# A kernel for a recommender tower: where the gather queue stops for its own landings

## The chip, the cores and the metric

The kernel runs on one core of one Trainium2 chip. The metric is device time in microseconds (us) of one execution. The engines are TensorE (PE in the profile, with PEld for its weight loads), VectorE (DVE), ScalarE (ACT), GpSimd (POOL), and SyncE (SP), which here only issues DMAs.

## The reference

```python
# ids: (2048, 32); 32 tables of 1000, 1250, 12500 or 125000 rows of 16 floats; dense_ctx: (2048, 16)
e = jnp.stack([tbl_f[ids[:, f]] for f in range(32)], axis=1)      # (2048, 32, 16)
z = jnp.sum(e[:, row, :] * e[:, col, :], axis=2)                  # all 496 pairs of fields, (2048, 496)
h = jnp.concatenate([z, dense_ctx], axis=1)                       # (2048, 512)
h = jnp.maximum(h @ W_top1 + b_top1, 0.0)                         # 512 -> 512
h = jnp.maximum(h @ W_top2 + b_top2, 0.0)                         # 512 -> 256
y = h @ W_top3                                                    # 256 -> 1
```

## The kernel before, in words

The batch of 2048 rows is cut into 16 tiles of 128 rows (tile 0 to tile 15, `TILES`). For each tile the kernel needs 32 embedding rows for each of its 128 samples.

The 17 fields with small tables (`SMALL`) are looked up on TensorE: their tables stand in SBUF, ScalarE makes `distance` and `onehot` from the ids that SyncE has brought in as `gids` (`load_gids`, 544 KB for each tile), and VectorE picks the right candidate out of the bank (`pick`, L489).

The 15 fields with large tables are gathered from HBM by GpSimd: one indirect DMA for a field and a tile (L387), 128 rows of 64 bytes, into its own place in `emb`. `emb` has room for all 16 tiles, so a gather never waits for its destination. The 15 gathers of a tile are issued in order, in three groups of 7, 5 and 3 (`GROUPS`). Gather number k of the program is place k % 15 of tile k // 15; there are 240. Each counts 16 on the semaphore `landed[g][t % 2]` of its group and its tile's parity (in the last tile on `last_landed`). From tile 2 on, GpSimd waits ahead of each group until VectorE has finished that group's products of two tiles before (`made`).

VectorE multiplies the pairs: the small fields with each other (`small_products`, L499), then, when a group has landed, the group with all fields before it (`group_with_before`, L508) and the fields inside the group (`circle`, L517, and L527). It sums the last part of the pairs itself (`sum_pairs`, L536); the first 384 pairs are summed and turned by TensorE (`sum_chunk`, L682), the rest only turned (`turn`, L689). The layers (`layer1` L709, `layer2` L720, `layer3` L727) run on TensorE on pairs of tiles, between the look-ups of the tiles ahead. Tile 15 has an end of its own (L822, L845, L853).

The program of each engine is written out by hand; tiles 2 to 13 are a loop of two tiles on TensorE, VectorE and ScalarE, while GpSimd's and SyncE's are unrolled.

Two places deal with the end of a "row", which is what the kernel calls the 15 gathers of a tile. After the last gather of each tile but the last, GpSimd waits until it has landed. And SyncE, ahead of the `gids` of a tile, waits in `wait_for_row` for the end of the row four tiles before it, from tile 4 on. The same point of SyncE's program also waits until ScalarE has read the old ids (`distance_made`) and, one DMA earlier, until TensorE has turned the last chunk of an earlier tile (`summed`).

Of the kernel before, what the change touches and what calls it, by code (L numbers as in the profile page):

```python
# [6 lines left out]
B, F, D = 2048, 32, 16  # L7
N_DENSE, H1, H2 = 16, 512, 256
N_PAIRS = F * (F - 1) // 2
TILES = B // P  # L10
# [18 lines left out]
S = len(SMALL)  # L29
# [21 lines left out]


GROUPS = [7, 5, 3]
N_GATHERS = (TILES - 1) * (F - S)
GROUP_AT = [S + sum(GROUPS[:g]) for g in range(len(GROUPS) + 1)]

ROW_FROM = 3
ROW_ENDS = [k for k in range(N_GATHERS) if k % (F - S) in (F - S - 1,)]

SHIFTS = (S - 1) // 2  # L60
CIRCLES = [(GROUPS[0] - 1) // 2, (GROUPS[1] - 1) // 2, 0]
# [55 lines left out]
def dlrm_tower(nc, dense, ids, small_ids, ids_dram, tables, w1, b1, w2, b2, w3, out):  # L117
    with ExitStack() as ctx:
# [3 lines left out]
        def sem(name):  # L122
            return ctx.enter_context(nc.semaphore(name))
# [93 lines left out]
        landed = [[sem(f"landed{g}_{i}") for i in range(2)] for g in range(len(GROUPS))]  # L217
# [38 lines left out]
        GROUP_STEPS = [GROUP0_STEP, GROUP1_STEP, BANK_STEP]  # L256
        STEPS = 7

        def landings(t, g, i):
            return 16 * (t // 2 * GROUPS[g] + i + 1)  # L260

        COPIES = 3
        LAST_TILE = TILES - 1

# [4 lines left out]
        def steps_done(t, step):  # L269
            return STEPS * t + step + 1  # L270
# [5 lines left out]
        def chunks_done(t, c):  # L276
            return CHUNKS * t + c + 1
# [11 lines left out]
        def stretches_done(t, k):  # L289
            return len(STRETCHES) * (t - 1) + k + 1  # L290
# [3 lines left out]
        def load_tables(eng, r, skip=0, count=None):  # L294
            first, n = ROUNDS[r]
            for i in range(first + skip, first + (count or n)):
                rows = tables[SMALL[i]].rearrange("(p x) d -> p (x d)", x=CANDS[i])
                at = slice(CAND_AT[i] * D, CAND_AT[i + 1] * D)
                eng.dma_start(tab[0:EVEN, at], rows[0:EVEN, :]).then_inc(tab_loaded[r], 16)  # L299
                eng.dma_start(tab[EVEN:ROWS, at], rows[EVEN:ROWS, :]).then_inc(tab_loaded[r], 16)  # L300

        @block.sync
        def _(sp):
            sp.dma_start(ids_flat[:], small_ids.rearrange("f (p n) -> p f n", n=SUB)).then_inc(flat_loaded, 16)
            load_tables(sp, 0)

            def load_gids(t):
                sp.dma_start(gids[:, t % 2, :], scratch[t * S * P:(t + 1) * S * P].rearrange("(o x) -> o x", o=1)
                             .to_broadcast([P, S * P])).then_inc(gids_loaded[t % 2], 16)

            def load_dense(t):
                sp.dma_start(z_last[:, t % 2, N_SUMS:N_SUMS + N_DENSE], dense_v[:, t, :]
                             ).then_inc(dense_loaded[t % 2], 16)

            def wait_for_row(gather):

                end = min((k for k in ROW_ENDS if k >= gather), default=None)
                if gather >= 0 and end is not None:
                    tile, place = end // (F - S), end % (F - S) + S
                    g = max(g for g in range(len(GROUPS)) if GROUP_AT[g] <= place)  # L320
                    sp.wait_ge(landed[g][tile % 2], landings(tile, g, place - GROUP_AT[g]))

            sp.wait_ge(groups_steps, 4)
            sp.dma_start(scratch.rearrange("(p x) -> p x", p=P), groups_f16[:].rearrange("p f n -> p (f n)")
                         ).then_inc(groups_stored, 16)
            load_tables(sp, 2)
            load_tables(sp, 4, 0, 2)
            sp.wait_ge(groups_stored, 16)
            load_gids(0)
            load_tables(sp, 4, 2)  # L330
            load_tables(sp, 5)
            load_gids(1)
            load_dense(0)
            load_dense(1)
            sp.dma_start(w1_sb[:], w1.rearrange("(c p) n -> p c n", p=P)).then_inc(w_loaded, 16)
            sp.dma_start(w2_sb[:], w2.rearrange("(c p) n -> p c n", p=P)).then_inc(w_loaded, 16)
            sp.dma_start(w3_sb[:], w3).then_inc(w_loaded, 16)
            sp.dma_start(b1_sb[:], b1).then_inc(w_loaded, 16)
            sp.dma_start(b2_sb[:], b2).then_inc(w_loaded, 16)
            sp.wait_ge(first_onehot, 1)  # L340
            load_gids(2)
            for t in range(2, TILES):

                if t + 1 < TILES:
                    sp.wait_ge(distance_made, stretches_done(t - 1, len(STRETCHES) - 1))
                    wait_for_row((t - 3) * (F - S) + ROW_FROM)
                    load_gids(t + 1)
                sp.wait_ge(summed, chunks_done(t - 2, CHUNKS - 1))
                load_dense(t)

            out_row = out.rearrange("b o -> o b")
            sp.wait_ge(y_copied, LAST_UNIT + 1)
            sp.dma_start(out_row[:, 0:LAST_TILE * P], y[:, 0:LAST_TILE * P]).then_inc(stored, 16)
            sp.wait_ge(y_copied, LAST_UNIT + 2)
            sp.dma_start(out_row[:, LAST_TILE * P:B], y[:, LAST_TILE * P:B]).then_inc(stored, 16)
            sp.wait_ge(stored, 32)

        @block.gpsimd
        def _(pool):
            nc.gpsimd.iota(row_int[:], pattern=[[1, 1]], base=0, channel_multiplier=1).then_inc(iotas_made, 1)  # L360
            nc.gpsimd.iota(cand_int[:], pattern=[[1, SLOTS]], base=0, channel_multiplier=0).then_inc(iotas_made, 1)
            nc.gpsimd.iota(field_int[:], pattern=[[1, TENS], [0, SLOTS]], base=0, channel_multiplier=0
                           ).then_inc(iotas_made, 1)
            nc.gpsimd.iota(place_int[:], pattern=[[1, TENS * SLOTS]], base=0, channel_multiplier=0
                           ).then_inc(iotas_made, 1)
            nc.gpsimd.memset(ident[:], 0.0).then_inc(ident_zeroed, 1)
            pool.wait_ge(ident_zeroed, 1)
            nc.gpsimd.affine_select(out=ident[:], in_=ident[:], compare_op=ALU.not_equal, fill=1.0, base=0,
                                    pattern=[[-1, P]], channel_multiplier=1).then_inc(ident_ready, 1)

            pool.wait_ge(first_ids_loaded, 16)
            for t in range(TILES):
                if t == 1:
                    pool.wait_ge(ids_loaded, 16)
                for g, n in enumerate(GROUPS):
                    if t >= 2:

                        pool.wait_ge(made, steps_done(t - 2, GROUP_STEPS[g]))
                    for i in range(n):
                        f = FIELDS[GROUP_AT[g] + i]  # L380
                        at = (PLACES[g] + i) * D
                        done = landed[g][t % 2]
                        if t == LAST_TILE:
                            for k, (group, first, count) in enumerate(LAST_PIECES):
                                if group == g and first <= i < first + count:
                                    done = last_landed[k]
                        nc.gpsimd.indirect_dma_start(  # L387
                            emb[:, t, at:at + D], None, tables[f],
                            bass.IndirectOffsetOnAxis(ap=idx[:, t, f:f + 1], axis=0)
                        ).then_inc(done, 16)  # L390
                        if t * (F - S) + GROUP_AT[g] + i - S in ROW_ENDS:
                            pool.wait_ge(done, landings(t, g, i))

        @block.vector
        def _(dve):
# [698 lines left out]
```

## Time and profile before

| what | value |
|---|---|
| time, median of 3 | 338.55 us (337.84 to 341.89) |
| profiled execution | 340.16 us |
| its span, first to last instruction | 338.4 us |
| PE busy | 276.4 us (82%), 2208 instructions |
| DVE busy | 246.8 us (73%) |
| POOL busy | 228.3 us (67%), 250 instructions |
| ACT busy | 138.0 us (41%) |
| granted TensorE clock, mean | 0.96 |

Busy shares are means over the whole span. The profiled execution lies 1.8 us above its own span and 1.6 us above the median of the timed runs. GpSimd's busy time counts only the time in which an instruction runs, not the steps between two of them. For some of the gathers the trace has no landing time.

### The profile page before, as it was taken

To read this page: it belongs to the slowest core of one execution; us is meant where nothing else is said; L and a number is where in the kernel's file an instruction comes from. 1 tells how busy PE (TensorE), PEld (TensorE's weight loads), DVE (VectorE), ACT (ScalarE), POOL (GpSimd) and SP (SyncE) were. 2 spreads that over 40 slices of the span, in tenths; PEclk is the share of its full clock that TensorE was granted. 3 is DMA by queue.
4 is the path that set the end of the run, shared out by engine and by line. 5 is a ranking of instruction groups with operands and counts; after the bars stand their busy time and mean duration, and the time that the engine had idled before them with its cause. 6 is when DMAs were issued, how large, how long until landed. Compare 5 with 4: busy or idle time off the path is not lost.

```text
span 338.4 us, 6271 instructions
## 1 busy us (share of the span) xinstructions
PE 276.4 (82%) x2208; PEld 237.9 (70%) x2208; DVE 246.8 (73%) x326; ACT 138.0 (41%) x262; POOL 228.3 (67%) x250
## 2 busy tenths in 40 slices
PE   0557977899989876996879888797869987699897
PEld 0246966789878855895669776676748876589695
DVE  7699899588878679496666948667595766849371
ACT  2984655236353526243252623335262242212322
POOL 6747757677676766767677676767767676776740
PEclk9997999599999999899989999999997999989999
DMA  6690020202020202002020020202012000000000
GB/s 150 188 324 16 7 75 9 74 6 76 6 73 6 74 7 70 9 6 73 5 74 7 7 72 6 75 6 73 7 13 66 5 8 7 9 6 8 7 7 2
DMA packets 19035, 14.50 MB, mean 43 GB/s; under 512 B 9727, under 2 KB 16461, under 8 KB 19022
## 3 DMA queue, kind: packets, MB, share of 16 engines
q1 hardware_dynamic: 10284, 11.69, 10.9%
q0 software_dynamic: 7680, 1.98, 6.0%
q10 hardware_dynamic: 1058, 0.66, 0.7%
q8 instruction: 7, 0.11, 0.1%
q14 instruction: 6, 0.05, 0.0%
HBM read 14.24 MB, written 0.08 MB: 42 GB/s over the span
## 4 chain that ended last, share of the span: by engine, by line
POOL 46%; issue 19%; PE 12%; DMA 11%; DVE 7%; ACT 3%; SPq 1%; DVEq 0%; POOLq 0%; ACTq 0%
POOL emb L387 46%; DMA emb<-tbl,idx 10%; PE bank L709 3%; PE bank L682 3%; DVE emb L489 2%; PE bank L720 2%; DVE prod L499 1%; PE bank L822 1%; PE bank L664 1%; DMA tab<-tbl 1%; ACT bank L867 1%; DVE mask L457 1%; DVE prod L508 1%; SPq L299 1%; ACT parts L871 1%
## 5 line engine op out<-in xcount | busy, mean ns | idle before, releaser
L387 POOL DMA_INDIRECT emb<-tbl,idx x240 | 227.0, 946 | 97.3 <-issue 67.7
L508 DVE TENSOR_TENSOR prod<-emb,bank 128x1904 f32<-128x1904 f32 (+5 forms) x51 | 94.4, 1853 | 66.8 <-DMA emb<-tbl,idx 66.8
L682 PE MATMUL bank<-ident,prod 128*128 128x128 f32 x768 | 97.4, 281 | 0.0
L682 PEld LDWEIGHTS bank<-ident,prod 128*128 128x128 f32 x768 | 92.8, 196 | 1.1 <-issue 0.2
L664 PE MATMUL bank<-parts,onehot 125*128 125x160 bf16 (+1 forms) x816 | 71.9, 235 | 0.0
L664 PEld LDWEIGHTS bank<-parts,onehot 125*128 125x128 bf16 x816 | 62.0, 101 | 10.1 <-issue 0.5
L709 PE MATMUL bank<-zT,w_sb 128*128 128x256 f32 (+1 forms) x256 | 63.0, 394 | 0.7 <-ACT zT L924 0.7
L659 PE MATMUL bank<-far_ten,named_ten 100*128 100x480 bf16 (+1 forms) x64 | 23.1, 360 | 41.1 <-DVE emb L489 33.5
L709 PEld LDWEIGHTS bank<-zT,w_sb 128*128 128x128 f32 x256 | 48.4, 208 | 6.6 <-ACT zT L924 0.9
L489 DVE TENSOR_REDUCE emb<-bank 128x480 f32 (+5 forms) x96 | 52.0, 581 | 1.4 <-PE bank L664 1.2
L659 PEld LDWEIGHTS bank<-far_ten,named_ten 100*128 (+1 forms) x64 | 6.5, 101 | 50.6 <-issue 28.1
L917 ACT COPY bank<-emb 128x112 f32 (+3 forms) x32 | 7.8, 243 | 83.9 <-DVE prod L508 83.9
L499 DVE TENSOR_TENSOR prod<-bank,emb 128x2176 f32<-128x2176 f32 x16 | 38.6, 2414 | 1.2 <-ACT bank L910 1.2
L536 DVE TENSOR_REDUCE z_last<-prod 128x22 f32<-128x352 f32 (+3 forms) x32 | 34.8, 1086 | 2.2
L896 ACT ACTIVATE onehot<-distance,one 125x1152 bf16<-125x1152 bf16 (+1 forms) x30 | 35.9, 1199 | 0.0
L930 ACT ACTIVATE h1T<-bank,b_sb 128x256 f32<-128x256 f32 (+1 forms) x32 | 14.6, 457 | 51.8 <-PE bank L709 51.8
L886 ACT ACTIVATE distance<-gids,minus_row 125x1152 bf16<-125x1152 f16 (+1 forms) x30 | 34.4, 1194 | 0.3
L720 PE MATMUL bank<-h1T,w_sb 128*128 128x256 f32 (+1 forms) x128 | 28.3, 366 | 0.0
L720 PEld LDWEIGHTS bank<-h1T,w_sb 128*128 128x128 f32 x128 | 22.2, 191 | 2.2
L517 DVE TENSOR_TENSOR prod<-bank,emb 128x336 f32<-128x336 f32 (+1 forms) x32 | 13.1, 410 | 7.3 <-ACT emb L919 6.4
L659 PE MATMUL bank<-far_eight,named_eight 70*128 70x512 bf16 (+1 forms) x32 | 11.3, 354 | 6.7 <-DVE emb L489 6.7
L924 ACT COPY zT<-bank 128x512 f32<-128x512 f32 x15 | 8.6, 573 | 5.3 <-PE bank L689 5.3
(72 smaller groups left out, 118.6 us busy)
## 6 DMA issues: line engine op xcount, KB each, us to landing
gids<-small_ids_f SPq DMA_DIRECT2D x16, 544.0 KB, 3.8
emb<-tbl,idx POOLq DMA_INDIRECT x240, 2.3
w_sb<-w SPq DMA_DIRECT2D x1, 1024.0 KB, 6.5
w_sb<-w SPq DMA_DIRECT2D x1, 512.0 KB, 6.7
tab<-tbl SPq DMA_DIRECT2D x7, 56.0 KB
tab<-tbl SPq DMA_DIRECT2D x5, 70.0 KB
tab<-tbl ACTq DMA_DIRECT2D x5, 70.0 KB
z_last<-dense SPq DMA_DIRECT2D x16, 8.0 KB, 1.6
```

Of the source, the lines that this page charges most:

```text
L387: nc.gpsimd.indirect_dma_start(emb[:, t, at:at + D], None, tables[f], bass.IndirectOffsetOnAxis(ap=idx[:, t, f:f + 1], axis=0)).then_inc(d ...
L489: nc.vector.tensor_reduce(emb_at(t, SMALL_PLACE + first, n).rearrange("p a x -> p (a x)"), bank[:, from_bank, 0:width_of(r)].rearrange("p ...
L499: nc.vector.tensor_tensor(prod[:, 0:PAIR_AT[1] * D].rearrange("p (k x) -> p k x", k=SHIFTS), strided(bank[:, E_BANK, 0:S * D], [[0, SHIFTS ...
L508: return nc.vector.tensor_tensor(prod[:, at * D:(at + n * a) * D].rearrange("p (j i d) -> p j i d", j=n, d=D), strided(emb_at(t, PLACES[g] ...
L536: nc.vector.tensor_reduce(z_last[:, place, first - SUM_AT:end - SUM_AT], prod[:, first * D:end * D].rearrange("p (a d) -> p a d", d=D), AX ...
L659: nc.tensor.matmul(bank[:, to_bank, 0:n * w], named[0:rows, bass.ts(t, P)], far[0:rows, field * w:(field + n) * w], start=True, stop=False)
L664: mm = nc.tensor.matmul(look, onehot[:, place, i, :], parts[:, k, CAND_AT[i] * D:CAND_AT[i + 1] * D], start=False, stop=(i == first + n - ...
L682: mm = nc.tensor.matmul(bank[:, Z_BANK + place, c * P:(c + 1) * P], v[:, d, :], ident[:], start=(d == 0), stop=(d == D - 1), is_transpose= ...
L709: mm = nc.tensor.matmul(bank[:, H1_BANK + n % 2, 0:cols], w1_sb[:, c, n * P:(n + 1) * P], z_of(c, half), start=(c == 0), stop=(c == CHUNKS ...
L720: mm = nc.tensor.matmul(bank[:, H2_BANK, m * cols:(m + 1) * cols], w2_sb[:, c, m * P:(m + 1) * P], h1T[:, c, 0:cols], start=(c == 0), stop ...
L886: nc.scalar.activation(distance[:, first * P:(first + n) * P].rearrange("p (f j n) -> p f j n", f=n, n=SUB), gids[0:ROWS, place, :].rearra ...
L896: nc.scalar.activation(onehot[:, place, first:first + n, :].rearrange("p f b -> p (f b)"), distance[:, first * P:(first + n) * P], ACT.Rel ...
```

## The change

The stop on GpSimd is moved from the end of each tile to every sixth gather: it waits after gather k when k % 6 is 5, in every tile but the last. There were 15 such stops (k = 14, 29, ..., 224); now there are 37 (k = 5, 11, ..., 221). As 6 and 15 have a common multiple of 30, the pattern repeats with two tiles: an even tile has stops after places 5 and 11, an odd tile after places 2, 8 and 14. SyncE's `wait_for_row` is taken away. The gathers, their order, their semaphores and all other engines are as before.

```diff
-N_GATHERS = (TILES - 1) * (F - S)
-ROW_FROM = 3
-ROW_ENDS = [k for k in range(N_GATHERS) if k % (F - S) in (F - S - 1,)]
+RUN = 6
...
-            def wait_for_row(gather):
-
-                end = min((k for k in ROW_ENDS if k >= gather), default=None)
-                if gather >= 0 and end is not None:
-                    tile, place = end // (F - S), end % (F - S) + S
-                    g = max(g for g in range(len(GROUPS)) if GROUP_AT[g] <= place)
-                    sp.wait_ge(landed[g][tile % 2], landings(tile, g, place - GROUP_AT[g]))
...
                     sp.wait_ge(distance_made, stretches_done(t - 1, len(STRETCHES) - 1))
-                    wait_for_row((t - 3) * (F - S) + ROW_FROM)
                     load_gids(t + 1)
...
-                        if t * (F - S) + GROUP_AT[g] + i - S in ROW_ENDS:
-                            pool.wait_ge(done, landings(t, g, i))
+                        place = GROUP_AT[g] + i - S
+                        if t < LAST_TILE and (t * (F - S) + place) % RUN == RUN - 1:
+                            pool.wait_ge(done, 16 * (t // 2 * n + i + 1))
```

GpSimd before, tiles 2 and 3. A row is one gather, or several that follow without a wait (x6); in brackets stand the semaphores that the first of them waits for, `made` for the products of two tiles before and `landed...` for the stop.

```order
L387 DMA emb<-tbl,idx 128x16 [waits made,landed2_1]
L387 DMA emb<-tbl,idx 128x16 x6
L387 DMA emb<-tbl,idx 128x16 [waits made]
L387 DMA emb<-tbl,idx 128x16 x4
L387 DMA emb<-tbl,idx 128x16 [waits made]
L387 DMA emb<-tbl,idx 128x16 x2
L387 DMA emb<-tbl,idx 128x16 [waits made,landed2_0]
L387 DMA emb<-tbl,idx 128x16 x6
```

GpSimd in the changed kernel, from the start of tile 2 to the first gathers of tile 3 (L387 has become L373).

```order
L373 DMA emb<-tbl,idx 128x16 [waits made,landed2_1]
L373 DMA emb<-tbl,idx 128x16 x5
L373 DMA emb<-tbl,idx 128x16 [waits landed0_0]
L373 DMA emb<-tbl,idx 128x16 [waits made]
L373 DMA emb<-tbl,idx 128x16 x4
L373 DMA emb<-tbl,idx 128x16 [waits made,landed1_0]
L373 DMA emb<-tbl,idx 128x16 x2
L373 DMA emb<-tbl,idx 128x16 [waits made]
L373 DMA emb<-tbl,idx 128x16 x2
L373 DMA emb<-tbl,idx 128x16 [waits landed0_1]
```

The stop at the end of tile 2 (landed2_0) is gone, and three others have come: after place 5 (landed0_0) and place 11 (landed1_0) of tile 2, and after place 2 of tile 3 (landed0_1).

SyncE in the loop, before: the last waits ahead of `gids` of two tiles.

```order
L308 DMA gids<-small_ids_f 128x2176 [waits landed2_0,distance_made]
L312 DMA z_last<-dense 128x16 [waits summed]
L308 DMA gids<-small_ids_f 128x2176 [waits landed2_1,distance_made]
L312 DMA z_last<-dense 128x16 [waits summed]
L308 DMA gids<-small_ids_f 128x2176 [waits landed2_0,distance_made]
```

And in the changed kernel (L308 has become L303).

```order
L303 DMA gids<-small_ids_f 128x2176 [waits distance_made]
L307 DMA z_last<-dense 128x16 [waits summed]
L303 DMA gids<-small_ids_f 128x2176 [waits distance_made]
L307 DMA z_last<-dense 128x16 [waits summed]
L303 DMA gids<-small_ids_f 128x2176 [waits distance_made]
```

The waits on `landed...` are gone and the order of the DMAs is the same.

## Rows read from the trace of the kernel before

**Rows 1.** The chain of work that ended last, shares of the span by engine.
```profile
POOL 46%; issue 19%; PE 12%; DMA 11%; DVE 7%; ACT 3%; SPq 1%; DVEq 0%; POOLq 0%; ACTq 0%
```

**Rows 2.** Waits of the whole run: in total us, times, longest.
```profile
DVE prod L508 <- DMA emb<-tbl,idx: 66.8, 26, 4.0
...
POOL emb L387 <- DMA emb<-tbl,idx: 28.0, 15, 4.3
```

**Rows 3.** The same view, from 60 to 290 us alone.
```profile
POOL emb L387 <- DMA emb<-tbl,idx: 19.2, 12, 1.7
```

**Rows 4.** Timeline of POOL around a tile's end: start, duration, idle time before.
```profile
125.12 0.94 POOL L387 DMA_INDIRECT emb<-tbl,idx  x1 [0.30 <-issue]
127.63 0.94 POOL L387 DMA_INDIRECT emb<-tbl,idx  x1 [1.56 <-DMA emb<-tbl,idx]
128.88 0.95 POOL L387 DMA_INDIRECT emb<-tbl,idx  x1 [0.30 <-issue]
```

**Rows 5.** Two tiles of the loop: busy time and instructions of each engine.
```profile
187.78:227.80 40.02, 33.22 (x277) 28.34 (x275) 28.55 (x33) 16.02 (x30) 28.33 (x31) 1.00 0.15 35
```

**Rows 6.** Timeline of POOL in the first 50 us.
```profile
9.44 0.95 POOL L387 DMA_INDIRECT emb<-tbl,idx  x1 [0.30 <-issue]
...
18.19 0.94 POOL L387 DMA_INDIRECT emb<-tbl,idx  x1 [0.30 <-issue]
...
20.69 0.95 POOL L387 DMA_INDIRECT emb<-tbl,idx  x1 [0.30 <-issue]
25.92 1.03 POOL L387 DMA_INDIRECT emb<-tbl,idx  x1 [4.28 <-DMA emb<-tbl,idx]
...
43.51 0.94 POOL L387 DMA_INDIRECT emb<-tbl,idx  x1 [0.31 <-issue]
47.39 0.94 POOL L387 DMA_INDIRECT emb<-tbl,idx  x1 [2.94 <-DMA emb<-tbl,idx]
```

**Rows 7.** Two single gathers at the start (18.19 and 20.69 us): issue to landing.
```profile
DMA to landing us min/median/max: 5.8/5.8/5.8
...
DMA to landing us min/median/max: 5.0/5.0/5.0
```

**Rows 8.** Stretches of 3 us at the start: last three numbers clock, DMA share, GB/s.
```profile
9.00:12.00 3.00, 3.00 (x11) 1.20 (x10) 1.89 (x3) 2.97 (x7) 2.08 (x4) 1.00 0.58 175
...
18.00:21.00 3.00, 3.00 (x40) 2.52 (x39) 3.00 (x7) 2.48 (x5) 2.20 (x3) 1.00 1.01 343
```

**Rows 9.** Timeline: a `gids` load; last gather of tile 7, and the load after it.
```profile
113.70 0.38 SPq L308 DMA_DIRECT2D gids<-small_ids_f  x1
...
165.26 0.95 POOL L387 DMA_INDIRECT emb<-tbl,idx  x1 [0.31 <-issue]
...
172.35 0.38 SPq L308 DMA_DIRECT2D gids<-small_ids_f  x1
```

**Rows 10.** Gathers at 81.19, 113.86 and 115.11 us: issue to landing.
```profile
DMA to landing us min/median/max: 3.7/3.7/3.7
...
DMA to landing us min/median/max: 3.3/3.3/3.3
...
DMA to landing us min/median/max: 2.6/2.6/2.6
```

**Rows 11.** Timeline of the end.
```profile
294.46 0.31 PE L659 MATMUL bank<-far_ten,named_ten 100*128 100x320 bf16 x1 [2.42 <-DVE emb L489]
...
325.45 0.95 POOL L387 DMA_INDIRECT emb<-tbl,idx  x1 [0.30 <-issue]
...
329.14 1.17 DVE L536 TENSOR_REDUCE z_last<-prod 128x61 f32<-128x976 f32 x1
...
332.04 0.27 PE L689 MATMUL bank<-ident,z_last 128*128 128x128 f32 x1
```

**Rows 12.** DMA issues: median us from issue to landing.
```profile
emb<-tbl,idx POOLq DMA_INDIRECT x240, 2.3
...
gids<-small_ids_f SPq DMA_DIRECT2D x16, 544.0 KB, 3.8
```

More of the change, by code:

```diff
@@ L257, in dlrm_tower @@
         STEPS = 7
-        def landings(t, g, i):
-            return 16 * (t // 2 * GROUPS[g] + i + 1)
         COPIES = 3
```

## The prediction, made before the changed kernel ran

> **What bounds the kernel now.** I read the chain that ended last first. GpSimd holds 46% of it, "issue" 19% and DMA 11% [rows 1]: these three are the gathers, the steps between them, and their landings. Then the waits: VectorE waits 66.8 us in 26 places for a gather to land [rows 2], about twice in each tile. So VectorE is fed by the gathers, and not the other way about. The reverse wait, GpSimd held up by `made`, is not among the rows of waits with a time that counts, so GpSimd runs on its own clock from the first gather to the last.
>
> That clock is simple. One gather starts 1.25 us after the one before it, 0.95 us of instruction and 0.30 us of step; at a tile's end the next gather starts 2.51 us after the last, as the landing has to come first [rows 4]. In 60 to 290 us the 12 stops have 19.2 us of idle time ahead of them [rows 3], 1.60 each, in place of the ordinary 0.30. **One stop costs 1.30 us.** A tile is then 15 x 1.25 + 1.30 = 20.05 us, two tiles 40.1, and the stretch of two tiles is 40.02 us long [rows 5]. In it TensorE is busy 33.22 us and VectorE 28.55 [rows 5]. The 82% of TensorE on the page is a mean with a start and an end in it, where it works off a backlog; in the loop it has some 7 us of room in each pair of tiles. GpSimd's issue is the bound.
>
> The last part is different. TensorE waits 2.42 us at 294.46 [rows 11], and from there to 332 us it has work nearly all the time. The last sums of VectorE end at 329.14 + 1.17 = 330.31, but TensorE turns them only at 332.04 [rows 11]: at the very end the gathers have 1.7 us of room.
>
> **The stops, in the loop.** Nothing else on GpSimd changes: the 240 gathers stay, so 240 x 1.25 stays. The 15 stops become 37. Queued behind each new stop are the next gathers, and behind them VectorE's products, which wait for the landings already [rows 2]; so a stop's price goes into every later product. From k = 30 (the start of tile 2) to k = 209 (the end of tile 13) there are stops at k = 35, 41, ..., 203, which is 29, where before there were 11 (44, 59, ..., 194). That is 18 more x 1.30 = **23.4 us**. A stop can't be much cheaper than 1.30: the gather has to land, and its median landing is 2.3 us [rows 12], which with the 0.2 to 0.3 us from a landing to the next start (2.51 - 2.3; I take 0.25) is 2.55 in place of 1.25. With the rounding of these rows a stop is 1.2 to 1.4, so 21.6 to 25.2 us.
>
> The Trainium skill, page "DMA: Bandwidth & Descriptors", section "Anatomy of one DMA — SWDGE (gpsimd) path", puts the fixed cost of such a DMA at about 2.0 us, nearly all of it completion latency. By that figure a stop would be an estimated 2.0 + 0.25 - 1.25 = 1.0 us, and the 18 stops 18 us; the rows have 1.30 for the same thing, so the rows stand.
>
> **The start.** Here a stop costs something else, since tables and weights are coming in. Before, the first stop is at 20.69: next start 25.92, which is 3.98 over the ordinary 1.25; the second at 43.51, next start 47.39, 2.63 over [rows 6]. New first stop: k = 5, issued at 9.44 [rows 6], where the trace shows no landing. The nearest are 5.8 us at 18.19 and 5.0 at 20.69 [rows 7], with a DMA share of 1.01 about them, against 0.58 at 9 to 12 us [rows 8]; the other end is a quiet 2.3. I take 3.5, as the queues are half full, and the next start is 9.44 + 3.5 + 0.25 = 13.2 (2.5 late; 1.3 to 4.8). Second stop: k = 11, issued at 13.2 + 5 x 1.25 = 19.45, in the thick of the weights. Landings there come at 18.19 + 5.8 = 24.0 to 20.69 + 5.0 = 25.7, whenever they were issued, so I take 24.5; k = 12 starts at 24.75, k = 15 at 28.5. Before it was 25.92: **2.6 late** (2.0 to 3.8), as the old stop at k = 14 is gone. The stops at k = 17 and 23 add 1.3 each. The stop at k = 29 is there in both, but now comes some 5 us later and after the burst that made it 2.63: -1.3. Sum at k = 30: 2.6 + 2.6 - 1.3 = **3.9 us** (2.5 to 6.5). It is not hidden, though VectorE does not wait for gathers this early: GpSimd isn't held by VectorE there, so its lateness stays to the end.
>
> **The `gids` loads.** `wait_for_row` costs nothing now: the load at 172.35 comes 7.1 us after the last gather of tile 7 [rows 9], that gather has landed 4.8 us before, and what SyncE waits for is TensorE's turn. Taking the wait away saves nothing and lets nothing start sooner; priced at 0, and bounded by 0 and 0. But the loads meet the stops in a new way. A gather issued 0.16 us after a `gids` load (113.86 against 113.70) lands in 3.3 us, the next one, 1.4 after, in 2.6; the longest in the loop is 3.7 [rows 9, 10]. Before, no stop was near: the load comes 7.1 us after a stop. Now, after the stop at the end of an odd tile, place 5 of the even tile is issued 2.55 + 5 x 1.25 = 8.8 us after place 14, and it is a stop. That is 1.7 us behind the load: I take the 2.6, 0.3 over, in some five tiles (4 to 12): **1.5 us**. The ends are 0 and 5 x 1.4 = 7. After an even tile the stop at place 2 comes 3.75 us after place 14 and the one at place 8 12.55 us after it, both clear of the load (3.8 us long [rows 12]).
>
> **The end.** Counted from k = 209, TensorE's backlog runs to 332 us as before. The new stops at k = 215 and 221 move the last gather by 2.6 - 1.3 = 1.3 us against k = 209 (the old stop at 224 is gone), and it has 1.7 us of room [rows 11]. Cost 0 (0 to 1.3).
>
> **Sum.** 3.9 + 23.4 + 1.5 + 0 = 28.8 us. The span of 338.4 becomes 367.2, the profiled execution 340.16 + 28.8 = 369.0. The median of the timed runs was 1.6 below the profiled execution; on it, 338.55 + 28.8 = 367.4, which I give as **367.5 us**, 8.5% slower.
>
> **Rival 1: stops hit by the loads.** The even tiles' stop at place 5 slides onto the `gids` load, and so do those of odd tiles at place 8 if SyncE's load comes late. A landing of 3.7 in place of 2.3 is 1.4; in ten tiles 14 in place of 1.5: 380 us at the worst, 374 if only the even tiles are hit (7 for 1.5). For it: the loads and gathers share the DMA engines, and 3.3 to 3.7 was seen. Against it: the 7.1 us from a tile's end to the load are a chain of VectorE and TensorE work that the change doesn't touch, and the delay has gone down to 0.3 by 1.4 us.
>
> **Rival 2: part of it is hidden.** TensorE is 82% busy, and if its work and VectorE's were the true bound, with the gathers ahead, the stops would cost only what is over. Deciding point: the gathers would have to be ahead of VectorE, and VectorE's 66.8 us of waits for them [rows 2] say they aren't. If half is hidden: 353 us.
>
> **Rival 3, not slower: a shorter queue makes each gather cheaper.** If the 1.25 us of a gather held time spent on a queue filled by the ones before it, stops every six would keep it shallow. It decides from 28.8 / 240 = 0.12 us for each gather; with 0.12 the time is 338.5 again, with more it is below. Against it: the first gather after a stop takes 0.94 us and is followed at 1.25 like the last one before the stop [rows 4]. There is no slope in the tile.
>
> **How the numbers follow.** Forecast 0.78 (362 to 373: stops 21.6 to 25.2, start 2.5 to 6.5, loads 0 to 4, end 0 to 1.3, and some 1 us of the runs' own spread), rival 1 0.12, rival 2 0.08, rival 3 0.02. The range takes in the forecast and the lower part of rival 1: 362 to 375. This kernel's runs spread by 1%, so 2% (6.8 us, at 331.8 and 345.3) is about what a measurement can tell from no change. Slower by over 2%: forecast, rival 1 and nearly all of rival 2, 0.97; same 0.02, faster 0.01.
>
> **What the profile after would show.** The wait of POOL for its own gathers 37 times, some 28.0 + 22 x 1.6 = 63 us and up to 7 more; steps of 1.25 between gathers as before; two tiles of the loop in 2 x 15 x 1.25 + 5 x 1.30 = 44.0 us; k = 30 at about 51.3 (47.39 before) and the last gather near 325.5 + 30 = 355.5; TensorE's and VectorE's busy time unchanged, their waits longer. I would be wrong if gathers start less than 1.25 us apart, if `made` holds GpSimd, if stops in even tiles last 2.5 us and more, or if the end no longer fits into TensorE's backlog.

## The result and the profile after

| | before | after |
|---|---|---|
| median | 339.08 us (10 runs, 337.84 to 342.02) | 371.58 us (10 runs, 369.88 to 373.62) |
| ratio | | 1.0943 (95% interval 1.0896 to 1.099) |
| span of the profiled execution | 338.4 us | 370.8 us |
| POOL, DVE, PE busy | 228.3, 246.8, 276.4 us | 228.1, 248.2, 291.7 us |

The change made the kernel 9.4% slower, 32.5 us; the two spans lie 32.4 apart. The forecast was 367.5 us, 28.8 more than before, in a range of 362 to 375. Of the four runs of the first kernel with fewer matmuls below, two, its profiled one among them, are more than 1.5% above its fastest and are left out of its ratio.

The chain that ended last, by engine, and then the waits (in total us, times, longest), answer to [rows 1, 2]:

```profile
POOL 47%; issue 24%; DMA 16%; PE 11%; DVE 1%; ACT 1%; DVEq 0%; POOLq 0%; ACTq 0%
```
```profile
DVE prod L495 <- DMA emb<-tbl,idx: 105.0, 37, 5.3
POOL emb L373 <- DMA emb<-tbl,idx: 68.5, 37, 4.1
```

POOL's share of the chain hardly moved, but the landings in it went from 11% to 16% and "issue" from 19% to 24%. VectorE has nearly left it (7% to 1%), and TensorE's share is about the same (12% and 11%). GpSimd now stops 37 times for its own landings, 68.5 us in all where it was 28.0, and VectorE waits 105.0 us for gathers where it was 66.8. POOL's busy time did not change: the whole loss is idle time between gathers.

The timeline of POOL at the first two stops (k = 5 at 9.43 and k = 11 at 20.73 us) and the first gather of tile 2, start, duration and idle time before, answers to [rows 6]:

```profile
9.43 0.94 POOL L373 DMA_INDIRECT emb<-tbl,idx  x1 [0.30 <-issue]
...
14.48 0.95 POOL L373 DMA_INDIRECT emb<-tbl,idx  x1 [4.11 <-DMA emb<-tbl,idx]
...
20.73 0.94 POOL L373 DMA_INDIRECT emb<-tbl,idx  x1 [0.30 <-issue]
25.53 0.94 POOL L373 DMA_INDIRECT emb<-tbl,idx  x1 [3.85 <-DMA emb<-tbl,idx]
...
52.65 0.94 POOL L373 DMA_INDIRECT emb<-tbl,idx  x1 [1.68 <-DMA emb<-tbl,idx]
```

The stop at k = 5 takes 5.05 us to the next gather, the one at k = 11 4.80. Tile 2 begins at 52.65, where it was 47.39: the start is 5.3 us late. In the seven other kernels below that have the same stops up to k = 29 it begins between 52.40 and 53.43, so 5.0 to 6.0 us late.

In the loop, timelines of POOL, SP and TensorE's turn (L676) around the stop after place 5 of an even tile: tile 2, tile 10 and tile 12.

```profile
58.89 0.95 POOL L373 DMA_INDIRECT emb<-tbl,idx  x1 [0.30 <-issue]
59.25 0.43 SPq L303 DMA_DIRECT2D gids<-small_ids_f  x1
63.47 0.95 POOL L373 DMA_INDIRECT emb<-tbl,idx  x1 [3.63 <-DMA emb<-tbl,idx]
...
234.80 0.27 PE L676 MATMUL bank<-ident,z_last 128*128 128x128 f32 x1
235.48 0.43 SPq L303 DMA_DIRECT2D gids<-small_ids_f  x1
237.21 0.94 POOL L373 DMA_INDIRECT emb<-tbl,idx  x1 [0.30 <-issue]
239.75 0.94 POOL L373 DMA_INDIRECT emb<-tbl,idx  x1 [1.60 <-DMA emb<-tbl,idx]
...
279.95 0.27 PE L676 MATMUL bank<-ident,z_last 128*128 128x128 f32 x1
280.63 0.43 SPq L303 DMA_DIRECT2D gids<-small_ids_f  x1
281.23 0.95 POOL L373 DMA_INDIRECT emb<-tbl,idx  x1 [0.30 <-issue]
285.02 0.94 POOL L373 DMA_INDIRECT emb<-tbl,idx  x1 [2.84 <-DMA emb<-tbl,idx]
```

Read the distance from the load to the gather that is waited for. In tile 10 the gather is issued 1.73 us after the load and the stop is an ordinary one, 2.54 us. In tile 12 it is 0.60 after the load and takes 3.79; in tile 2 it is just ahead of the load (0.36) and takes 4.58. The same stop of tiles 4, 6 and 8, 1.55 to 1.78 us behind its load, takes 2.66, 2.95 and 2.77.

Why the load came late in tile 12 is a second reading. The windows from the last gather of the odd tile to the load give busy time and instructions of each engine, then the granted TensorE clock:

```profile
228.40:235.48 7.08, 4.91 (x41) 3.56 (x41) 6.92 (x10) 4.05 (x9) 4.55 (x5) 1.00 0.07 6
272.44:280.63 8.19, 6.28 (x41) 4.17 (x41) 8.03 (x10) 4.17 (x9) 5.36 (x6) 0.79 0.06 6
```

The same 41 matmuls took 4.91 us at a granted clock of 1.00 (2.4 GHz all through) and 6.28 at 0.79 (partly at 1.2 GHz), and the turn, with SyncE's load behind it, came 1.1 us later. In all profiled executions with every sixth gather's stops in the loop, or with the even tiles' stop moved to place 4 or 7, the load of an even tile from 4 to 12 comes 7.0 to 7.2 us after the odd tile's last gather where this window has a clock of 1.00, and 7.8 to 9.3 us where it has 0.82 or less.

The end, of before (first row) and of after (the others):

```profile
285.39 0.94 POOL L387 DMA_INDIRECT emb<-tbl,idx  x1 [0.30 <-issue]
```
```profile
317.64 0.95 POOL L373 DMA_INDIRECT emb<-tbl,idx  x1 [0.30 <-issue]
...
359.03 0.94 POOL L373 DMA_INDIRECT emb<-tbl,idx  x1 [0.30 <-issue]
...
363.18 1.17 DVE L523 TENSOR_REDUCE z_last<-prod 128x61 f32<-128x976 f32 x1
364.41 0.33 PE L676 MATMUL bank<-ident,z_last 128*128 128x128 f32 x1
```

From the last gather of tile 13 to the end of the span it was 338.4 - 285.39 = 53.0 us and is 370.8 - 317.64 = 53.2: the end costs nothing. But VectorE's last sums now end at 364.35 and the turn is at 364.41, so the 1.7 us of room [rows 11] is used up.

The change by stretches, from these rows: start 5.3, tiles 2 to 13 27.0 (265.0 against 238.0 us from k = 30 to k = 209), end 0.1; together 32.4.

### The profile page after: what moved, and what is told of

The parts are those of the page before. It is cut to its first block, busy times and chain, and to the rows that moved or that the text cites. A ratio compares the mean times of both kernels' runs of the same rounds, so it can differ in the third digit from the quotient of the medians.

```text
span 370.8 us, 6258 instructions
## 1 busy us (share of the span) xinstructions
PE 291.7 (79%) x2208; PEld 248.2 (67%) x2208; DVE 248.2 (67%) x326; ACT 137.2 (37%) x262; POOL 228.1 (62%) x250
## 4 chain that ended last, share of the span: by engine, by line
POOL 47%; issue 24%; DMA 16%; PE 11%; DVE 1%; ACT 1%; DVEq 0%; POOLq 0%; ACTq 0%
POOL emb L373 47%; DMA emb<-tbl,idx 15%; PE bank L696 3%; PE bank L669 3%; PE bank L707 1%; PE bank L809 1%; DVE prod L486 1%; PE bank L651 1%; DMA idx<-ids 1%; PE bank L832 1%; PE bank L714 0%; DVE emb L476 0%; ACT h2T L922 0%; PE bank L646 0%; ACT zT L911 0%
## 5 line engine op out<-in xcount | busy, mean ns | idle before, releaser
L373 POOL DMA_INDIRECT emb<-tbl,idx x240 | 226.9, 945 | 131.1 <-DMA emb<-tbl,idx 68.5
L495 DVE TENSOR_TENSOR prod<-emb,bank 128x1904 f32<-128x1904 f32 (+5 forms) x51 | 94.6, 1855 | 105.0 <-DMA emb<-tbl,idx 105.0
L669 PE MATMUL bank<-ident,prod 128*128 128x128 f32 x768 | 103.9, 293 | 0.0
L669 PEld LDWEIGHTS bank<-ident,prod 128*128 128x128 f32 x768 | 99.2, 199 | 1.4 <-issue 0.6
L651 PE MATMUL bank<-parts,onehot 125*128 125x160 bf16 (+1 forms) x816 | 75.3, 241 | 0.0
L651 PEld LDWEIGHTS bank<-parts,onehot 125*128 125x128 bf16 x816 | 64.7, 104 | 9.9 <-issue 0.7
L646 PE MATMUL bank<-far_ten,named_ten 100*128 100x480 bf16 (+1 forms) x64 | 24.3, 380 | 58.4 <-DVE emb L476 52.7
L707 PE MATMUL bank<-h1T,w_sb 128*128 128x256 f32 (+1 forms) x128 | 29.1, 373 | 0.0
L917 ACT ACTIVATE h1T<-bank,b_sb 128x256 f32<-128x256 f32 (+1 forms) x32 | 14.5, 452 | 36.6 <-PE bank L696 36.6
L707 PEld LDWEIGHTS bank<-h1T,w_sb 128*128 128x128 f32 x128 | 23.1, 199 | 2.4
L897 ACT COPY bank<-emb 128x272 f32 (+1 forms) x16 | 6.2, 388 | 20.7 <-DVE prod L495 20.4
```

Source lines behind the costliest of these rows:

```text
L373: nc.gpsimd.indirect_dma_start(emb[:, t, at:at + D], None, tables[f], bass.IndirectOffsetOnAxis(ap=idx[:, t, f:f + 1], axis=0)).then_inc(d ...
L495: return nc.vector.tensor_tensor(prod[:, at * D:(at + n * a) * D].rearrange("p (j i d) -> p j i d", j=n, d=D), strided(emb_at(t, PLACES[g] ...
L646: nc.tensor.matmul(bank[:, to_bank, 0:n * w], named[0:rows, bass.ts(t, P)], far[0:rows, field * w:(field + n) * w], start=True, stop=False)
L651: mm = nc.tensor.matmul(look, onehot[:, place, i, :], parts[:, k, CAND_AT[i] * D:CAND_AT[i + 1] * D], start=False, stop=(i == first + n - ...
L669: mm = nc.tensor.matmul(bank[:, Z_BANK + place, c * P:(c + 1) * P], v[:, d, :], ident[:], start=(d == 0), stop=(d == D - 1), is_transpose= ...
L707: mm = nc.tensor.matmul(bank[:, H2_BANK, m * cols:(m + 1) * cols], w2_sb[:, c, m * P:(m + 1) * P], h1T[:, c, 0:cols], start=(c == 0), stop ...
```

## The experiments

All kernels below are the changed kernel with the edit that is shown. `RUN` has become `STOPS`, the list of the gathers with a stop, and the condition ahead of the wait asks if the gather is in it; where no other list is shown, it is that of the changed kernel. `wait_for_row` is gone in all. The theory: GpSimd's issue is the bound, a stop costs what its landing takes beyond the ordinary step, and what a landing takes depends on the load it meets. The rivals: SyncE's missing wait, an engine that hides part, a cheaper gather when the queue is short.

### The stops of before, without SyncE's wait

```diff
-RUN = 6
+STOPS = [k for k in range(225) if k % 15 == 14]
```

> The changed kernel with the 15 stops of before (after the last gather of each tile), so that only SyncE's wait_for_row is missing against before. Theory (a stop costs its landing, 1.30 us in the loop, and wait_for_row nothing): 339.1 us as before, within 1. Rival (the missing wait lets gids loads run into gathers and so carries part of the 32.5 us): 342 us or more.

Measured: 340.23 us (12 runs), ratio to before 1.0018 (0.9996 to 1.0041). `wait_for_row` is worth nothing that shows (the interval ends at 0.4%, 1.4 us), so the 32.5 us are GpSimd's stops.

### The new stops at the start alone, and in the loop alone

```diff
+STOPS = [5, 11, 17, 23, 29] + [k for k in range(30, 225) if k % 15 == 14]   # start alone
+STOPS = [14, 29] + [k for k in range(30, 225) if k % 6 == 5]                # loop alone
```

> Stops as in the changed kernel up to gather 29 (k = 5, 11, 17, 23, 29), and from tile 2 on those of before (end of each tile). Theory (GpSimd is never held by another engine, so lateness at the start stays to the end): 339.1 + 5.3, the lateness that the changed kernel has at k = 30, is 344.4 us. Rival (VectorE and TensorE still have their own backlog here, which hides it): 339 to 341 us.

Measured: 345.66 us, ratio 1.0196 (1.0143 to 1.0249), so 6.3 us more than the kernel before, measured beside it (339.4). Its tile 2 begins at 53.15 us, 5.8 later than before. A delay at the start is not hidden.

> Stops as in before up to gather 29 (k = 14, 29), and from tile 2 on every sixth as in the changed kernel. Theory: 371.6 - 5.3 for the start, and another 2 less as the stop at k = 35 no longer meets the gids load: 364.3 us. Rival (the start is hidden): 370 to 372 us.

Measured: 368.0 us, ratio 1.0822 (1.0766 to 1.0878). The start came back (tile 2 begins at 47.49, as before), the 2 us of the load did not. SP and POOL in its timeline, the stop after place 11 of tile 2, the gather at 62.70:

```profile
60.57 0.43 SPq L303 DMA_DIRECT2D gids<-small_ids_f  x1
...
62.70 0.94 POOL L373 DMA_INDIRECT emb<-tbl,idx  x1 [0.30 <-issue]
67.04 0.94 POOL L373 DMA_INDIRECT emb<-tbl,idx  x1 [3.39 <-DMA emb<-tbl,idx]
```

The stop at k = 35 is cheap here (2.72 us), but this one takes 4.34, though its gather is issued 2.13 us behind the load: the distance to the load is not the whole rule. What else it met is told at the end of the next part. The stop after place 8 of tile 3, 1.84 us behind a load, takes 3.35.

The two parts are 6.3 and 28.6 us over before, 34.9 together, where the whole change is 32.5; the intervals are 1.8 us wide on either side, and the loads that happen to be met differ.

### Twice the stops

```diff
+STOPS = [k for k in range(225) if k % 3 == 2]
```

> Stops after every third gather: 75 in place of 37. Theory: 38 more at 1.30 is 49.4 us; no stop then stands near a gids load (-4), and the start has two more in the burst of tables and weights (+3): 418 to 422 us. Rival (a shorter queue makes each gather cheaper, so the price of a stop falls with their number): under 405 us, and steps between gathers under 1.25 us.

Measured: 422.26 us (2 runs), ratio 1.2418 (1.2347 to 1.249). Waits, and a piece of POOL's timeline in the loop:

```profile
POOL emb L373 <- DMA emb<-tbl,idx: 130.7, 74, 5.2
```
```profile
202.53 0.95 POOL L373 DMA_INDIRECT emb<-tbl,idx  x1 [0.30 <-issue]
205.16 0.94 POOL L373 DMA_INDIRECT emb<-tbl,idx  x1 [1.68 <-DMA emb<-tbl,idx]
206.41 0.94 POOL L373 DMA_INDIRECT emb<-tbl,idx  x1 [0.31 <-issue]
```

The gather after a stop is followed at 1.25 us as ever. A queue that never holds more than three gathers does not make one cheaper, so the rival that would have ended on the other side is out.

### No stops

```diff
+STOPS = []
```

> No stop at all and no wait_for_row. Theory: the last gather is issued at 3 + 239 x 1.25 = 302 us in place of 325, and as TensorE has 33 to 34 us of work in what are then 37.5 us for two tiles, nearly all of it comes through: 339.1 - 21 = 318 us, up to 324 if TensorE's backlog at the start or the end takes some of it. Rival (stops keep the DMA queue short, and without them steps between gathers or landings grow): 335 us or more.

Measured: 318.19 us (6 runs), ratio 0.9372 (0.9338 to 0.9407): **6.3% faster than before**, and the fastest of all kernels here. Its timeline's last gather, and the waits:

```profile
301.63 0.94 POOL L373 DMA_INDIRECT emb<-tbl,idx  x1 [0.30 <-issue]
```
```profile
POOL emb L373 <- issue: 70.1, 230, 0.3
DVE prod L495 <- DMA emb<-tbl,idx: 30.8, 16, 2.9
```

All 239 steps but the first are 1.25 us, and GpSimd has no wait for a landing at all. It is no longer the bound alone: TensorE and VectorE, 12% and 7% of the chain that ended last before, now have 35% and 13% of it.

```profile
PE 35%; POOL 30%; issue 14%; DVE 13%; ACT 4%; DMA 2%; SPq 1%; DVEq 1%; ACTq 0%
```

From k = 30 to k = 209 it takes 223.5 us; before, with 11 stops, 238.0; every third, with 59 stops, 302.2. That is 14.5 / 11 = 1.32 and 78.7 / 59 = 1.33 us for a stop: one price, from 11 stops to 59. So a stop without a load in its way costs what the forecast used.

### The stop moved towards the load and away from it

```diff
+STOPS = [k for k in range(225) if (k % 6 == 5 and k % 30 != 5) or (k >= 30 and k % 30 == 7) or k == 5]
```

In the second kernel the 7 is a 4. Both have 37 stops.

> The changed kernel, but from tile 2 on the stop of the even tiles stands after place 7 in place of place 5: the same 37 stops, and the gather that is waited for is issued 4 us after the gids load, not 1 to 2 us. Theory (the loads that meet a stop cost 4.0 us in all, the stops at k = 35, 65, 95, 125 and 185 having steps of 4.58, 2.66, 2.95, 2.77 and 3.79 against 2.55): 367.6 us. Rival (the number of stops alone decides): 371.6 us.

> The changed kernel, but from tile 2 on the stop of the even tiles stands after place 4 in place of place 5: the same 37 stops, and the gather that is waited for is issued some 0.4 us after the gids load. Theory: in tiles 4 to 12 the step is 3.6 to 3.9 us, five times 1.2 more than a quiet one, in place of the 1.9 in all that place 5 pays there; in tile 2 the stop comes ahead of the load and saves 2. That is 6 - 1.9 - 2, so 373 to 375 us, and 6 to 7 us above the kernel with place 7. Rival (the number of stops alone decides): 371.6 us.

Measured: place 7 371.11 us, ratio 1.0917 (1.088 to 1.0954); place 4 372.74 us, ratio 1.098 (1.0934 to 1.1026); the place of the change, 5, 1.0943 (1.0896 to 1.099). The order is the expected one, the sizes are not, and the intervals overlap: in the medians this is inconclusive. In the profiled executions place 7 is the shorter: from k = 30 to k = 209 it takes 261.8 us, the changed kernel 265.0. But that is one execution of each, the fastest of six (369.68) against one 1.0 above its median (372.6). 261.8 - 238.0 = 23.8 us for 18 more stops, again 1.32 each. Place 4 takes 264.9, with long steps in two tiles only. Timeline of POOL and SP in one of these, tile 12:

```profile
279.20 0.43 SPq L303 DMA_DIRECT2D gids<-small_ids_f  x1
279.63 0.94 POOL L373 DMA_INDIRECT emb<-tbl,idx  x1 [0.30 <-issue]
283.52 0.94 POOL L373 DMA_INDIRECT emb<-tbl,idx  x1 [2.94 <-DMA emb<-tbl,idx]
```

In the tiles 6, 8 and 10 its loads came 8.6 to 8.7 us after the odd tile's last gather, 1.0 to 1.1 behind the gather that is waited for, and met nothing (steps of 2.54 to 2.67). The granted clock of these three windows is 0.80, and 1.00 in tiles 4 and 12, whose loads come after 7.0 and 7.1 us and are met. With place 7 it is 0.80 in tiles 6 to 12, whose loads come after 8.4 us. So the tiles in which a load comes late differ from kernel to kernel, and one profiled execution does not give the number for the others. That the place of the stop decides it is not shown.

### Less work for TensorE

```diff
-                    for k in range(PARTS):
+                    for k in range(2):
                         mm = nc.tensor.matmul(look, onehot[:, place, i, :],
...
```

> The changed kernel without the third of the three bf16 parts in the look-ups of the small fields: 272 of 816 matmuls are left out, a third of 75.3 us of TensorE's busy time, and the embeddings of the small fields have fewer digits. Theory (gather issue is the bound, TensorE only in the last 50 us): GpSimd's times as in the changed kernel, 371.6 less 1 to 3 us at the end. Rival (TensorE, 79% busy, is the bound for a part of the loop): 360 us or less.

Measured: 377.15 us (4 runs, 372.23 to 378.47), ratio 1.1017 (1.0938 to 1.1095). Neither theory expected more than the changed kernel's 1.0943 (1.0896 to 1.099), but the intervals overlap, and by this run alone it isn't clear that the kernel with 272 matmuls fewer is slower. Its profiled execution gave an idea: in all five even tiles from 4 to 12 the stop after place 5 takes 4.03, 3.93, 4.21, 3.92 and 3.78 us, and the loads come 8.3 to 9.3 us after the odd tile's last gather, not 7.1. In the changed kernel tile 12 alone was like that. From this came a theory with a test: the loss is not in TensorE's path, but in the stop that meets the load. For the test the stop of the even tiles stands after place 7, with the matmuls left out as above, and the kernel with place 5 is measured once more beside it.

```diff
+STOPS = [k for k in range(225) if (k % 6 == 5 and k % 30 != 5) or (k >= 30 and k % 30 == 7) or k == 5]
```

> The kernel without the third bf16 part of the look-ups (272 matmuls left out, fewer digits in the small fields), with the stops of the even tiles after place 7 in place of place 5. It was 377 us with place 5: GpSimd's even stops took 3.8 to 4.2 us as the gids load came 8.3 to 9.3 us after the odd tile's last gather, not 7.1. Theory (a later load, as TensorE turns later, met the stop, and nothing else made it slow): stops of 2.55 again, 53.0 + 261.8 + 53.6 us up to the end, 370 us. Rival (TensorE's lower clock, 0.887 in the mean, costs by itself): 375 us or more.

> The same with place 5, once more beside it (272 matmuls of the look-ups left out). Theory: 378 us when the loads meet the stops and 372 when they don't, a median of 374 to 378. Rival: as the one with place 7.

Measured side by side: place 7 370.91 us, ratio 1.092 (1.0873 to 1.0968); place 5 378.45 us (6 runs, 376.07 to 380.8), ratio 1.1147 (1.1093 to 1.1201). The intervals are apart, and that of place 5 is also above the changed kernel's (1.0896 to 1.099): the kernel with 272 matmuls fewer is **slower** than the one with all. Timeline of the repeat with place 5, TensorE's last transposes and turn, SP and POOL around tile 4's place 5, and the windows from the last gather of tile 3 to the load:

```profile
100.65 2.64 PE L669 MATMUL bank<-ident,prod 128*128 128x128 f32 x16
103.13 0.27 PE L676 MATMUL bank<-ident,z_last 128*128 128x128 f32 x1
103.81 0.43 SPq L303 DMA_DIRECT2D gids<-small_ids_f  x1
104.05 0.94 POOL L373 DMA_INDIRECT emb<-tbl,idx  x1 [0.30 <-issue]
108.09 0.94 POOL L373 DMA_INDIRECT emb<-tbl,idx  x1 [3.10 <-DMA emb<-tbl,idx]
```
```profile
95.25:103.81 8.56, 6.04 (x35) 4.18 (x35) 8.40 (x11) 4.35 (x9) 5.66 (x6) 0.80 0.08 7
```

The 35 matmuls from the last gather of tile 3 to the load run at a granted clock of 0.80; 16 transposes take 2.64 us there, and 1.96 at the full clock (at 107.24). The turn is late, the load is late, and it comes 0.24 us before the gather that GpSimd stops for: 4.04 us in place of 2.57. In the five tiles it is 4.04, 3.80, 3.39, 4.70 and 3.84, with loads 7.8 to 9.2 us after the odd tile's last gather, as in the first measurement.

Windows of the place 7 kernel around one load, and its load and stop, SP and POOL of tile 10:

```profile
229.00:238.43 9.43, 7.16 (x35) 4.72 (x35) 9.27 (x12) 4.34 (x9) 6.09 (x7) 0.64 0.07 6
```
```profile
238.43 0.43 SPq L303 DMA_DIRECT2D gids<-small_ids_f  x1
...
240.50 0.94 POOL L373 DMA_INDIRECT emb<-tbl,idx  x1 [0.30 <-issue]
243.33 0.94 POOL L373 DMA_INDIRECT emb<-tbl,idx  x1 [1.90 <-DMA emb<-tbl,idx]
```

TensorE is as slow here as with place 5 (0.64) and the load as late, as in three more of its five tiles, but the gather waited for is issued 2.07 us behind it, and the stop takes 2.83. With place 7 TensorE's lower clock (mean 0.894) costs nothing that shows; with place 5 the kernel is 7.5 us longer, as the late load falls on a stop.

### Smaller loads

```diff
-                sp.dma_start(gids[:, t % 2, :], scratch[t * S * P:(t + 1) * S * P].rearrange("(o x) -> o x", o=1)
-                             .to_broadcast([P, S * P])).then_inc(gids_loaded[t % 2], 16)
+                n = S * P if t < 3 else P
+                sp.dma_start(gids[:, t % 2, 0:n], scratch[t * S * P:t * S * P + n].rearrange("(o x) -> o x", o=1)
+                             .to_broadcast([P, n])).then_inc(gids_loaded[t % 2], 16)
```

> The changed kernel with a seventeenth of the gids load (32 KB in place of 544) from tile 3 on: the ids of 16 small fields are then those of an older tile, so their embeddings are of other rows. Theory (the stops that meet a load cost 4 us in the profiled execution of the changed kernel): all stops 2.5 to 2.65 us, 367.6 us. Rival (the number of stops alone decides): 371.6 us.

Measured: 371.95 us (6 runs), ratio 1.0963 (1.0918 to 1.1008): as the changed kernel. The theory's 367.6 missed, and the rival's 371.6 fits the median. But the stops at place 5 were not all quiet, as the rival would have them. SP and POOL around a stop, tile 6:

```profile
146.46 0.43 SPq L304 DMA_DIRECT2D gids<-small_ids_f  x1
146.84 0.94 POOL L374 DMA_INDIRECT emb<-tbl,idx  x1 [0.30 <-issue]
149.99 0.94 POOL L374 DMA_INDIRECT emb<-tbl,idx  x1 [2.21 <-DMA emb<-tbl,idx]
```

A load of 32 KB just ahead still makes the stop 3.15 us. At nearly the same distance (0.33 to 0.43) the load of 544 KB makes it 3.9 to 4.0, so a seventeenth of the bytes takes away something over half of the excess over 2.57. The rest may hang on the load's count of pieces, which did not change (288 packets on SyncE's queue around either load); that wasn't tried. These stops came to 2.0 us over the quiet price in its profiled execution, which from k = 30 to k = 209 takes 264.2 us. It also met loads in four tiles (6 to 12, at 0.3 to 0.6 us), where the changed kernel's profiled execution met one of these: the window ahead of them has a granted clock of 0.79 or 0.80, and the loads came 8.2 to 8.5 us after the odd tile's last gather. So this run changed the meetings as well as the size of the load, and its median does not price the loads of the changed kernel.

## Why the prediction was right, and where its sizes were off

- **The bound.** GpSimd's issue, on its own clock, shown from three sides: steps of 1.25 us in every kernel; the time moves with the stops in both directions (318.19, 339.08, 371.58, 422.26 us); a third of the look-up matmuls less makes nothing faster. Without stops TensorE shares the bound.
- **The price of a stop in the loop, 1.30 us.** Measured 1.32 to 1.33 with 11, 29 and 59 stops in the stretch. The term was 23.4 us and is 23.8 where no load is met. The Trainium skill (page "DMA: Bandwidth & Descriptors", section "Anatomy of one DMA — SWDGE (gpsimd) path") has about 2.0 us for the fixed part of such a DMA, by which the term was an estimated 18 us; the rows' landing of 2.3 us was the better base.
- **The start, 3.9 us.** Measured 5.3 in the profiled execution and 6.3 in the medians with that part alone. Mis-sized was the landing of k = 5: taken as 3.5 us by the DMA share, and it was about 4.8 (5.05 less 0.25 to the next start); k = 12 then starts at 25.53 (24.75 forecast). The stop at k = 17 was taken at the quiet price and took 3.22 us to the next gather, 0.7 more, with a packet of an instruction queue beside it (below).
- **The loads, 1.5 us.** In the profiled execution about 3.2 (265.0 - 261.8), or 3.9 as the six stops at place 5 lie over 2.57. The mechanism was named, and so was its place, but tile 2 was left out of the five tiles counted: its stop at place 5 met the load 0.36 us away and cost 2.0 of it. And the 7.1 us from an odd tile's end to the load is not fixed: it is 8.2 where TensorE's clock has dropped, and that made 1.2 in tile 12. This was rival 1's case in part; the argument against it, that the change doesn't touch that chain, failed, since with more stops TensorE is more idle and its clock lower (mean 0.968 with none, 0.960 before, 0.922 in the changed kernel, 0.907 with every third; 0.882 with the fewer matmuls). The Trainium skill, page "TensorE: Matmul & The Clock Gate", section "Part 1: The HAM clock gate (the "warmup" mystery)", says that the slow clock is the default and that activity releases it; these means agree.
- **`wait_for_row`, nothing.** Shown (ratio 1.0018).
- **The end, nothing.** 53.2 us against 53.0.
- **Sum.** 5.3 + 23.8 + 3.2 + 0.1 = 32.4 us, against 3.9 + 23.4 + 1.5 + 0 = 28.8. The two sizes that were off are the start and the loads.
- **Range and signs.** The upper ends of the forecast's terms (25.2, 6.5, 4 and 1.3 us) add up to 375.6 us, above the 373 named for it; the result, 371.58, lies under both. Two tiles of the loop took the forecast 44.0 us (98.67 to 142.69). Tile 2 began at 52.65 (51.3 forecast), the last gather at 359.03 (355.5). TensorE's busy time was forecast as unchanged and went from 276.4 to 291.7 us, the same 2208 matmuls at a lower clock. And one sign of being wrong did show: the stops of the even tiles 2 and 12 had 3.63 and 2.84 us of idle time, over the 2.5 named. It points at the loads, the term that was too small.
- **Rivals.** Nothing was hidden (rival 2), and no gather became cheaper (rival 3, every third and no stops).

Some long stops have no load near them, and the traces show what most of these met. The stop after place 11 of tile 2 takes 4.20 us in the kernel with fewer matmuls and place 7 (68.17 us), 9 us after the last load, and 2.50 in the kernel with place 7 and all matmuls (68.45 us). Their gathers, issue to landing, and the one line in which the DMA queues of the two stops differ (queue, packets, MB, share of 16 engines; the first kernel from 69.75 to 71.10 us):

```profile
DMA to landing us min/median/max: 3.9/3.9/3.9
...
DMA to landing us min/median/max: 2.2/2.2/2.2
```
```profile
q8 instruction: 1, 0.02, 5.7%
```

This is one packet of an instruction queue, and it starts 1.6 us after the gather's issue. Each profiled execution has six or seven of them. In all of them together, 279 stops after 30 us have no load in the 4 us ahead of the gather or the 2.6 behind it and no packet of an instruction queue; they take 2.43 to 2.73 us. Where a packet of q8 starts 0.3 to 0.4 us after the gather's issue, four stops take 2.75 to 2.99; at 0.7 to 1.0 five take 3.01 to 3.32, the one at k = 17 of the changed kernel (3.22) among them; at 1.6 to 2.1 four take 4.17 to 4.40, but three others (1.96 to 2.07) 2.45 to 2.63. The 4.34 of the loop-alone kernel has both a load 2.1 us ahead and such a packet 1.6 behind. The packets were not moved on purpose, so this is read from traces and not tested.

Open: the stop of 3.35 us in tile 3 of the loop-alone kernel is 1.84 us behind its load, with no such packet; other stops at 1.5 to 1.9 us took 2.54 to 2.97. That load itself took 4.5 us to land, where the median is 3.9; no run here tells why.

Open as well: how much of the load meetings is in the medians. The profiled executions of places 5 and 7 differ by 3.0 us, the medians by 0.5 with intervals that overlap. Nor do the other kernels with 37 stops and all matmuls differ clearly in the medians (371.11 to 372.74 us). Only with less work on TensorE, where all five tiles are hit, are the medians apart (378.45 and 370.91).

## What to carry to other kernels

Where an engine that issues DMAs is the bound, a wait for its own landing costs the landing and the restart less one step (here 2.3 + 0.25 - 1.25 = 1.3 us), once for each wait. In the loop here nothing behind it made that good. So count the waits, price one in a quiet stretch, and first ask if the last one there is needed. Price waits in the start apart, from landings there, and take the upper end. Then look for which other transfer falls on the gather that is waited for, and whose work sets that transfer's time.

## What the runs showed of the hardware that was not expected

Less work for TensorE made the kernel slower (378.45 against 371.58 us, in ratios to before 1.1147 against 1.0943), with a clock of 0.63 to 0.80 ahead of the load, and with a load that came 0.7 to 2.1 us later and fell on a stop. A small load (32 KB) issued 0.3 to 0.6 us ahead of a gather held up its landing by 0.2 to 0.6 us, a load 17 times its size by 1.2 to 1.5. The same load issued 0.3 to 0.5 us behind the gather held it up by 1.0 to 2.1, and 1.0 us behind not at all. A single packet of an instruction queue that started 1.6 us after a gather went with a landing 1.7 us longer (3.9 against 2.2). And GpSimd issues 240 gathers with no wait at all at the same 1.25 us: nothing filled up.
